# Attention on eight cores: the maximum's parts one step earlier, a gather ahead of the compressed product, and the value terms innermost

### What is the reference?

```
kc = kb.mean(3); vc = vb.mean(3)
sc = einsum('bhsd,bhnd->bhsn', q, kc) * scale
pc = msoftmax(sc, cmask)                              # compressed
oc = einsum('bhsn,bhnd->bhsd', pc, vc)
sel_scores = where(not_own, pc, -1.0)
top_idx = top_k(sel_scores, NSEL - 1)[1]              # one block
idx = concatenate([own_idx, top_idx])
sk, sv = take_along_axis(kb, idx), take_along_axis(vb, idx)
pf = msoftmax(einsum('bhsd,bhskd->bhsk', q, sk) * scale, fmask)
of = einsum('bhsk,bhskd->bhsd', pf, sv)               # own + selected
ow = einsum('bhsj,bhsjd->bhsd', pw, vw)               # window of 2 tokens
o = g[..., 0:1] * oc + g[..., 1:2] * of + g[..., 2:3] * ow
return o.transpose(0, 2, 1, 3).reshape(b, s, H * DH) @ Wo
```

### What does the change do?

On ScalarE the parts of the maximum of unit k are made in step k, behind the picks and the copies of selected values and ahead of the exponentials; before, they stood at the head of step k+1. ScalarE's copy of the first gather's values stands ahead of the copy of the compressed product. On TensorE the first gather of unit k-3 stands ahead of the compressed product of unit k-2. The selected values and the buffer of products are laid out with the terms innermost (128 values of 4, and of 9 terms), so GpSimd and VectorE write products with a stride of 9 elements from value to value, and VectorE's sum reads its terms side by side. GpSimd's part of the norm behind a feed-forward is split: the product with the gain goes ahead of tile 0, the inverse deviation stays ahead of tile 1. The numbers computed are the same.

```diff
@@ -427,7 +427,7 @@
         prob_t = [sb(f"prob_t{i}", [P, CHUNK], F32) for i in range(2)]
         k_sel = [sb(f"k_selected{i}", [P, BLK, GD], F32) for i in range(2)]
 
-        v_sel = [sb(f"v_sel{i}", [P, TILES, BLK, GD], F32) for i in range(GROUPS)]
+        v_sel = [sb(f"v_sel{i}", [P, TILES, GD, BLK], F32) for i in range(GROUPS)]
         o_cmp = [sb(f"o_cmp{i}", [P, TILES, GH, VW], F32) for i in range(GROUPS)]
         c_sc = [sb(f"c_scores{i}", [P, 2, TILES, GH], F32) for i in range(GROUPS)]
         max_part = [[sb(f"max{i}_part{part}", [P, TILES, GH], F32R) for part in range(2)] for i in range(GROUPS)]
@@ -444,8 +444,10 @@
         gate = sb("gate_exps", [P, GATES, NW], F32)
         g_in = sb("gate_in", [P, TILES, GATES * GH], F32)
 
-        v_prod = [sb(f"v_prod{i}", [P, 2 * BLK + 1, GD], F32) for i in range(2)]
-        l_prod = [t[:, 0:HALVES * BLK, :].rearrange("p (f c) n -> p f c n", f=HALVES) for t in v_prod]
+        TERMS = 2 * BLK + 1
+        v_prod = [sb(f"v_prod{i}", [P, TERMS * GD], F32) for i in range(2)]
+        v_terms = [t[:].rearrange("p (n c) -> p n c", c=TERMS) for t in v_prod]
+        l_prod = [t[:, 0:HALVES * BLK * GD].rearrange("p (f c n) -> p f c n", f=HALVES, n=GD) for t in v_prod]
 
         o_tok = st.o_tok
         o_t = sb("o_t", [P, S], F32)
@@ -592,20 +594,21 @@
         def weigh_tile(eng, gi, g, j):
 
             half, r = divmod(j, BLK)
-            vp = v_prod[j % 2][:].rearrange("p c (h d) -> p c h d", h=GH)
+            vp = v_terms[j % 2].rearrange("p (h d) c -> p h d c", h=GH)
 
             def weigh(out, values, w):
                 return eng.tensor_tensor(out, values, spread(w, DH), ALU.mult)
 
-            fw = exf[g][:, j, :, :].rearrange("p h c -> p c h")
-            weigh(vp[:, 0:BLK], v_sel[g][:, j].rearrange("p c (h d) -> p c h d", h=GH), fw[:, BLK:, :])
-            weigh(vp[:, BLK:BLK + r + 1],
+            fw = exf[g][:, j, :, :]
+            eng.tensor_tensor(vp[:, :, :, 0:BLK], v_sel[g][:, j].rearrange("p (h d) c -> p h d c", h=GH),
+                              fw[:, :, BLK:].unsqueeze(2).to_broadcast([P, GH, DH, BLK]), ALU.mult)
+            weigh(vp[:, :, :, BLK:BLK + r + 1].rearrange("p h d c -> p c h d"),
                   tok_vg[gi % 3][:, half * BLK:half * BLK + r + 1, 0:GD].rearrange("p c (h d) -> p c h d", h=GH),
-                  fw[:, 0:r + 1, :])
+                  fw[:, :, 0:r + 1].rearrange("p h c -> p c h"))
             if r == 0:
-                weigh(vp[:, BLK + 2], prev_v[g][:, half, :].rearrange("p (h d) -> p h d", h=GH),
+                weigh(vp[:, :, :, BLK + 2], prev_v[g][:, half, :].rearrange("p (h d) -> p h d", h=GH),
                       exw[g][:, 0, j * GH:(j + 1) * GH])
-            return weigh(vp[:, BLK + r + 1], o_cmp[g][:, j, :, 0:DH], exc[g][:, 0, j * GH:(j + 1) * GH])
+            return weigh(vp[:, :, :, BLK + r + 1], o_cmp[g][:, j, :, 0:DH], exc[g][:, 0, j * GH:(j + 1) * GH])
 
         by_r = lambda t: t.rearrange("p (f r) h -> p f r h", f=HALVES)
         as_jh = lambda t: t.rearrange("p (j h) -> p j h", h=GH)
@@ -700,7 +703,7 @@
                     if gi >= GROUPS:
                         pool.wait_ge(m["cmp_copied"], gi * UNITS - UNITS + 1)
                     v4 = tok_vg[gi % 3][:, :, 0:GD].rearrange("p (f r) n -> p f r n", f=HALVES)
-                    tmp = v_prod[0][:, 0:BLK, :].rearrange("p (f r) n -> p f r n", f=HALVES)
+                    tmp = v_prod[0][:, 0:BLK * GD].rearrange("p (f r n) -> p f r n", f=HALVES, n=GD)
                     g_.tensor_tensor(tmp, v4[:, :, 0:2, :], v4[:, :, 2:4, :], ALU.add).then_inc(m["vc_step"], 1)
                     pool.wait_ge(m["vc_step"], gi * 3 + 1)
                     g_.tensor_tensor(tmp[:, :, 0, :], tmp[:, :, 0, :], tmp[:, :, 1, :], ALU.add).then_inc(m["vc_step"], 1)
@@ -711,19 +714,21 @@
 
                 norms = [1]
 
-                def deviation(gain):
-
-                    norms[0] += 1
-                    if gain is not None:
-                        pool.wait_ge(m["centred"], norms[0])
-                        g_.tensor_tensor(ln.xg[:], ln.xc[:], gain.unsqueeze(1).to_broadcast([P, TILES, D]), ALU.mult).then_inc(m["gained"], 1)
-                    pool.wait_ge(m["var_ready"], norms[0])
-                    inverse_deviation(nc, st, ln).then_inc(m["rstd_ready"], 1)
-
-                def attention_deviation(it):
+                def deviation(gain, parts=(0, 1)):
+
+                    if 0 in parts:
+                        norms[0] += 1
+                        if gain is not None:
+                            pool.wait_ge(m["centred"], norms[0])
+                            g_.tensor_tensor(ln.xg[:], ln.xc[:], gain.unsqueeze(1).to_broadcast([P, TILES, D]), ALU.mult).then_inc(m["gained"], 1)
+                    if 1 in parts:
+                        pool.wait_ge(m["var_ready"], norms[0])
+                        inverse_deviation(nc, st, ln).then_inc(m["rstd_ready"], 1)
+
+                def attention_deviation(it, parts=(0, 1)):
 
                     pool.wait_ge(m["w_loaded"], (it // BATCH + 1) * 16 * W_DMAS)
-                    deviation(ln_gb[:, 0, :])
+                    deviation(ln_gb[:, 0, :], parts)
 
                 def ffn_deviation(s, b):
 
@@ -780,8 +785,8 @@
                     if units_after:
                         pool.wait_ge(m["local_ready"], (gi + 2) * (BLK + 1))
                     for j in range(0, TILES, 1 if units_after else 2):
-                        if j == 1 and has_ffn(gi - 1) and gi + 2 < GIS:
-                            attention_deviation((gi - 1) // GROUPS + BATCH)
+                        if j <= 1 and has_ffn(gi - 1) and gi + 2 < GIS:
+                            attention_deviation((gi - 1) // GROUPS + BATCH, [j])
                         r = j % BLK
                         if j >= 2:
                             pool.wait_ge(m["o_ready"], gi * TILES + j - 1)
@@ -792,9 +797,9 @@
                         last.then_inc(m["v_weighed"], 1)
                         pool.wait_ge(m["v_weighed"], gi * PAIR_TILES + (j if units_after else j // 2) + 1)
                         both = min(BLK, own_terms(r))
-                        vp = v_prod[j % 2]
-                        sums = vp[:, 0:both, :] if own_terms(r) <= BLK else vp[:, BLK:BLK + both, :]
-                        g_.tensor_tensor(sums, vp[:, 0:both, :], vp[:, BLK:BLK + both, :], ALU.add).then_inc(m["v_prod_ready"], 1)
+                        vp = v_terms[j % 2]
+                        sums = vp[:, :, 0:both] if own_terms(r) <= BLK else vp[:, :, BLK:BLK + both]
+                        g_.tensor_tensor(sums, vp[:, :, 0:both], vp[:, :, BLK:BLK + both], ALU.add).then_inc(m["v_prod_ready"], 1)
 
                 def low_expert_rows():
 
@@ -894,7 +899,8 @@
                         n, tiles = gathers(k)[part]
                         kv_sel = GA[n % 2][:, :].rearrange("p (t a c d) -> p t a c d", t=2, a=2, c=BLK)
                         act.wait_ge(m["gathered"], gi * GATHERS + n + 1)
-                        copy(v_sel[g][:, tiles[0]:tiles[-1] + 1, :, head * DH:(head + 1) * DH], kv_sel[:, :, 1]).then_inc(m["sel_copied"], 1)
+                        copy(v_sel[g][:, tiles[0]:tiles[-1] + 1, head * DH:(head + 1) * DH, :],
+                             kv_sel[:, :, 1].rearrange("p t c d -> p t d c")).then_inc(m["sel_copied"], 1)
 
                 def max_parts(gi, g, k):
 
@@ -942,16 +948,15 @@
                     for p in at_step(gi, k - 1):
                         piece(p)
                     one, two, three = (behind(gi, k, lag) for lag in (1, 2, 3))
-                    if one:
-                        max_parts(*one)
-                    if two:
-                        keep_compressed(*two)
                     if three:
                         keep_selected(*three, 0)
                     if two:
+                        keep_compressed(*two)
                         pick_first(*two)
                     if three:
                         keep_selected(*three, 1)
+                    if k < UNITS:
+                        max_parts(gi, gi % GROUPS, k)
                     if one:
                         probabilities(*one)
                         hot_keys(*one)
@@ -1167,11 +1172,10 @@
                     follows = lambda u: gi > 0 or u[2] > 0
                     if k < UNITS:
                         scores(gi, gi % GROUPS, k)
-                    if two:
-                        compressed(*two)
                     if three:
                         gather(*three, 0)
                     if two:
+                        compressed(*two)
                         first_hit(*two, follows(two))
                     if three:
                         gather(*three, 1)
@@ -1412,10 +1416,10 @@
                         dve.wait_ge(m["share_step"], (gi + 1) * SHARE_STEPS)
                     else:
                         dve.wait_ge(m["o_ready"], gi * TILES + j - 1)
-                    r, vp = j % BLK, v_prod[j % 2]
```

(6 more changed lines are left out.)

### What does the profiler show before the change?

One profiled execution on the slowest core, in us unless ns is written; L12 is line 12 of the kernel. 1 busy time (PEld: TensorE's weight loads), 2 busy tenths in 40 slices (PEclk: granted clock), 3 DMA queues, 4 the chain that ended last, 5 costly groups with the idle time before them and its releaser, 6 DMA issues. The chain is left out here.

```text
span 1159.2 us, 22552 instructions; the slowest of 8 cores (1146.8 to 1159.2 us)
## 1 busy us (share of the span) xinstructions
PE 1025.2 (88%) x7452; PEld 878.2 (76%) x7548; DVE 862.2 (74%) x1576; ACT 801.3 (69%) x2522; POOL 649.6 (56%) x801
## 2 busy tenths in 40 slices
PE   4499999999999999799998999999999999708998
PEld 3288888888888888688887888888888888605543
DVE  4343887888778778875787678877887787896754
ACT  3358787878777887576865787788777877405553
POOL 2241485958576757654867557766775767531000
PEclk9679999999999999988998899999999999858999
DMA  3132133203220422022310432032212220000000
GB/s 86 27 85 58 32 73 77 57 16 92 56 48 9 95 71 51 6 48 54 70 33 1 94 79 51 18 85 52 53 33 69 62 71 20 10 0 19 5 5 10
DMA packets 39490, 54.52 MB, mean 47 GB/s; under 512 B 11280, under 2 KB 29136, under 8 KB 39248
## 3 DMA queue, kind: packets, MB, share of 16 engines
q1 hardware_dynamic: 39216, 52.78, 19.1%
q10 hardware_dynamic: 160, 0.30, 0.1%
HBM read 5.85 MB, written 1.05 MB: 6 GB/s over the span
## 5 line engine op out<-in xcount | busy, mean ns | idle before, releaser
L1160 PE MATMUL bank<-kv_part,pick 128*128 128x256 f32 x1536 | 249.4, 299 | 1.5 <-DVE k_selected L1331 0.9
L1428 DVE TENSOR_REDUCE o_tok<-v_prod 128x128 f32<-128x512 f32 (+2 forms) x124 | 185.0, 1512 | 43.6 <-POOL v_prod L797 43.6
L1139 PEld LDWEIGHTS bank<-v_block_mean,prob_t 128*128 128x128 f32 x1536 | 194.1, 195 | 24.6 <-issue 21.6
L1160 PEld LDWEIGHTS bank<-kv_part,pick 128*128 128x128 f32 x1536 | 202.7, 192 | 9.7 <-ACT pick L931 1.1
L1139 PE MATMUL bank<-v_block_mean,prob_t 128*128 128x34 f32 x1536 | 196.3, 273 | 11.0 <-ACT prob_t L923 10.3
L923 ACT ACTIVATE prob_t<-bank 128x512 f32<-128x512 f32 x192 | 114.9, 598 | 95.2 <-PE bank L1109 94.0
L598 POOL TENSOR_TENSOR v_prod<-v_sel,exps 128x512 f32<-128x512 f32 x124 | 134.3, 1083 | 78.0 <-DVE o_tok L1428 54.1
L755 POOL TENSOR_TENSOR v_prod<-tok_queries,tok_keys 128x256 f32<-128x256 f32 (+1 forms) x64 | 107.0, 1681 | 95.7 <-DVE exps L1371 66.2
L1331 DVE TENSOR_TENSOR k_selected<-bank,tok_queries 128x256 f32<-128x256 f32 x256 | 104.1, 419 | 75.5 <-ACT v_sel L834 75.2
L1318 DVE TENSOR_REDUCE c_scores<-bank 128x2 f32<-128x512 f32 (+1 forms) x192 | 131.7, 686 | 23.7 <-PE bank L1090 18.8
L834 ACT ACTIVATE v_sel<-bank 128x256 f32<-128x256 f32 x256 | 97.4, 381 | 55.1 <-PE bank L1160 55.1
(11 more groups left out here) (283 smaller groups left out, 2176.1 us busy)
## 6 DMA issues: line engine op xcount, KB each, us to landing
q_stack<-q_parts SPq DMA_DIRECT2D x256, 128.0 KB, 2.3
k_stack<-k_part SPq DMA_DIRECT2D x256, 32.0 KB, 1.9
prev_keys<-tok_keys SPq DMA_DIRECT2D x32, 63.5 KB
prev_values<-tok_values_gates SPq DMA_DIRECT2D x32, 63.5 KB
w_in<-attn_w SPq DMA_DIRECT2D x4, 396.0 KB, 3.3
q_parts<-moe_w SPq DMA_DIRECT2D x1, 1024.0 KB, 5.8
conv_w_raw<-conv_w SPq DMA_DIRECT2D x2, 288.0 KB, 4.9
tokens_dram<-tokens SPq DMA_DIRECT2D x2, 256.0 KB, 2.0
```

Source lines behind the costliest of these rows:

```text
L1139: last = mm(PV[:, i * VW:(i + 1) * VW], prob_t[k % 2][:, tile_cols(f * len(tiles) + i)], vc[g][:, f, head, :], start=f == 0, stop=f == nk - 1)
L1160: last = mm(GA[n % 2][:, t * 2 * GD:(t + 1) * 2 * GD], pick[k % 2][:, tile_cols(f * len(tiles) + j - tiles[0])], cols, start=f == 0 and a ...
L1428: v.tensor_reduce(o_tok[:, j, :], src.rearrange("p c n -> p n c"), X_AXIS, ALU.add).then_inc(m["o_ready"], 1)
```

### What were the times without the change?

| | before |
|---|---|
| time, median of 3 (lowest to highest) | 1170.58 us (1157.26 to 1191.63) |
| the profiled execution's own time | 1160.91 us |
| span of the slowest core (core 6) | 1159.2 us |
| granted TensorE clock, core 6 | 0.951 |
| TensorE busy | 1025.2 us (88%) |
| VectorE busy | 862.2 us (74%) |
| ScalarE busy | 801.3 us (69%) |
| GpSimd busy | 649.6 us (56%) |

### What was predicted before the run?

The prediction took TensorE to bound the attention stage (busy 183.87 of 200 us). It summed 17 us for order, 4 through the norms and 5 at the end to 26 us off 1164 us: 1138 us, range 1112 to 1168.

### Did it help?

The kernel now needs 3.9% less time.

| | before | after |
|---|---|---|
| time, median of 4 (lowest to highest) | 1164.92 us (1157.26 to 1191.63) | 1113.01 us (1112.46 to 1116.17) |
| span of the slowest core | 1159.2 us | 1111.5 us |
| TensorE busy | 1025.2 us (88%) | 995.4 us (90%) |
| VectorE busy | 862.2 us (74%) | 794.5 us (71%) |
| ScalarE busy | 801.3 us (69%) | 786.5 us (71%) |

The ratio of the times is 0.9608 (95% interval 0.9583 to 0.9633), 3.9% faster, about 46 us. The ratio is formed without disturbed runs (the one of before at 1191.63 us is such a run), so it is not the ratio of the two medians.

A forecast was written before the change was run, and what follows sets the result against it.

The forecast's parts named there:

- its waits for the maximum's parts and for the probabilities: TensorE at the transposed scores and the compressed product: waits of 14.6 and 10.3 us should nearly go.
- The two orders: Parts one step earlier and gather in front: 17 of 25 us counted, some returning as waits for picks or key products.
- The sums: VectorE's weighted sums: 512 elements from 1059 ns, contiguous 686 ns; 896 elements from 1742 to about 1050 ns.
- the 65 us that VectorE gains: Shorter weighted sums take some 65 us off VectorE over the attention stage, most of it off the path.
- 4 us through the norms: Shorter way to the norms, where TensorE waits 15.0 us for h: an estimated 4 us gained.
- The 5 us at the end: At 1020 to 1040 us, TensorE idle: eight VectorE reductions, each 0.4 to 0.9 us shorter, give about 5 us.
- The change could gain only what TensorE is shown to wait for: Attention stage, TensorE-bound: gain limited to TensorE's waits, plus what VectorE alone sets at the end.
- The way to the other side: GpSimd's stride-nine products slow down, VectorE's 39.1 us wait doubles and reaches TensorE; near 1180 us; slower: 0.09.

### Why was the prediction right and where it was wrong?

The direction and the range held: 1138 us forecast with 1112 to 1168, measured 1113.01 us. The range held by 1 us only: the gain was 46 us where 26 were summed, because the sum added up parts that are not worth the same alone and together.

The main cause of the outcome is that the move of the maximum's parts needs the other two changes. The parts are the high and low part of each row's maximum, which ScalarE makes and TensorE subtracts from the transposed scores. Made one step earlier with nothing else changed, they left the kernel 20 us slower (1180.27 against 1159.80 us). With the gather in front of the compressed product the same move gave 8 us (1148.73 to 1140.70), and with the gather and the new layout it gave 27 us (1139.67 to 1113.01). The gather alone gave 11 us, the layout with the split norm 9 us (1151.08), and these two together 18. The parts with the layout and without the gather were not run.

The traces show how. ScalarE takes its work in program order. With the parts in the step of the scores, its exponential for one unit stands behind a value that VectorE makes for the next unit: in one step its input was done at 399.3 us and it started at 400.96. Without more, TensorE then waited 34.8 us for the probabilities (6.3 before, 130 to 960 us). The gather in front gives TensorE other work in that time, and with both orders that wait was 3.0 us. What then held the kernel up were VectorE's long sums: leaving out terms of them, in the old layout, took the kernel with both orders from 1140.70 to 1109.09 us. TensorE's wait for the last sums of a pass, 10.3 us with both orders, is gone in the changed kernel; ScalarE's wait for the maxima fell from 76.9 to 63.1 us. How much of the time each of these two is worth is not shown.

Step by step:

- TensorE bounds the attention, and its waits for the maximum's parts and for the probabilities would go. Right for the whole change: 14.6 us went to nothing and 10.3 to 1.7. The two orders were put at 17 us and measured 19 in the old layout. But each was argued by itself, and the earlier parts alone give no gain; they pass the wait on to the probabilities and make it larger.
- The sums would fall to about 686 ns for 512 elements and 1050 ns for 896. Right: 685 and 1079 ns. The Trainium skill states such a cost on its page "SBUF — State Buffer", in the note on cachelines in the section "Door 1: The DMA port swizzle": accesses that stay in one line of 16 bytes go at full bandwidth, each step to a new line pays. The trace agrees: terms 512 bytes apart took 1742 ns for 896 elements, terms side by side 1079.
- Most of the 65 us that VectorE gains would be off the path, worth 4 us through the norms and 5 at the end. This is the step that failed. On top of the new orders the layout gave 27 us, because they had put VectorE's sums on the path, as the run with terms left out shows. The layout alone did give 9 us, the forecast 4 and 5, but that agreement is luck: TensorE's wait for h, the way through the norms, stayed at 15.3 us, and on the mean of the eight cores 5.1 us came out of the passes. In the changed kernel the wait for h did fall to 10.6 us, the 4 us forecast, but through the order: the gather in front alone brought it to 9.7.
- The 5 us at the end were put on eight reductions between 1020 and 1040 us; six lie there, one ahead and one behind. The eight got 4.5 us shorter together, near the estimate. But in the last pass VectorE also multiplies, and its own products, now written at a stride of nine words, took 1.5 us more. So its way from the last denominators to its last sum fell by 3.3 us (33.9 to 30.6).
- The change could gain only what TensorE is shown to wait for, 25 us of it through the order. This failed too, for the whole change: in the stretch between the first and the last denominators the time fell by 37.4 us, TensorE's shown idle time by 11.6. A matmul's end is modelled in these traces, and a short wait can lie under it: eight matmuls of the compressed product took 0.98 us together, though each is shown with 273 ns on average. So by an estimate from these two numbers one starts about 0.1 us behind another, and a gap of up to some 0.17 us behind one would be shown as busy. The Trainium skill says on "TensorE: Matmul & The Clock Gate", in "Step-by-step: what each phase is for", that the drain of one matmul overlaps the fill of the next, and that a single isolated matmul cannot hide its drain. That the missing time lies in such gaps is a reading that no run here shows, and the two orders alone, which by the same reasoning should have given 30 us and more, gave 19.
- The way to the other side, GpSimd slowed by writing at a stride of nine words, did not come: its product of 512 selected values took 1083 ns before and 1054 after, that of 128 compressed values 403 and 437 ns, and its busy time stayed at 649 us. VectorE's wait for GpSimd in front of the sums did nearly double, from 43.6 to 80.5 us, and the kernel was faster all the same. That VectorE now comes sooner is seen on the other side: GpSimd's wait for VectorE's sums fell from 54.1 to 26.2 us.

The step times show where the gain lies. They are mean distances between ScalarE's starts of the hot entries (the one-hot matrices for the gathers) of two units, worked out from the timeline of each profiled run over the second to the fifteenth pass. About unit 3 to 5, VectorE also makes the softmax of the pass before; about unit 10 it also makes the two longest sums.

| | unit 3 to 5 | unit 10 to the next pass | whole pass |
|---|---|---|---|
| before | 9.17 us | 10.53 us | 58.57 us |
| parts moved alone | 9.91 us | 11.17 us | 59.87 us |
| both orders, old layout | 9.73 us | 10.33 us | 57.47 us |
| both orders, cut sums | 9.73 us | 9.14 us | 55.33 us |
| the changed kernel | 9.76 us | 9.27 us | 55.91 us |

The move of the parts alone makes both places longer, by 0.74 and 0.64 us. The layout on top of the orders takes 1.06 us off the second, two thirds of the 1.56 us that it takes off a pass, and cut sums take off 1.19; the first stays longer than it was before. A pass fell by 2.66 us in all, and 16 passes at that rate make 43 of the 46 us.

### What carries over to other kernels?

When an instruction is moved forward on an engine that works in order, ask which result of another engine it waits for, and what stands behind it: the wait it removes can come back, larger, at the instruction behind. Do not judge such moves one by one; a part that costs 20 us alone can be worth 27 us once its neighbours give the critical engine other work and make the awaited engine faster. And an engine with 26% idle time, as VectorE had, can still be late in two steps of twelve: price its savings at the steps in which others wait for it, not by its share of the span.

### What did the runs show that was not expected?

TensorE's shown idle time gave less than a third of what was won in the passes (11.6 of 37.4 us); the gaps between weight loads, 136.6 us before and 106.6 after, came nearer. GpSimd wrote four neighbouring words out of every nine as fast as a contiguous row (1054 against 1083 ns for 512 elements), and single words at that stride 8% slower (437 against 403 ns for 128, 1163 against 1080 for 512). VectorE paid more for single words at that stride, 1065 against 682 ns for 512 elements, and nothing for the four neighbouring ones (685 against 684 ns).
